# Graph layer on one core: third product on x1 itself, B applied to its result

**Trace summary.** How to read it: one execution, slowest core, us unless ns; L and a number is a source line. 1 busy time by engine, 2 the same in 40 slices (tenths; PEclk the granted TensorE clock), 3 DMA queues, 4 the chain that set the end, 5 groups by cost and what they waited for, 6 DMA issues and landing times.

```text
span 607.0 us, 9928 instructions
## 1 busy us (share of the span) xinstructions
PE 573.1 (94%) x3480; PEld 261.0 (43%) x3480; DVE 359.8 (59%) x628; ACT 264.9 (44%) x459; POOL 274.8 (45%) x396
## 2 busy tenths in 40 slices
PE   5369999999999999999999999999999999999993
PEld 5234455554555554555545454333443233333331
DVE  2988878788787889887879874257650000000035
ACT  2565766566666666675656675121121300000011
POOL 0575766676766666676667677500006000000023
PEclk9689999999999999999999999999999999999997
DMA  8999999999999999999999973569999999999993
GB/s 307 423 418 417 417 417 419 416 418 415 417 418 419 418 418 419 418 419 417 419 417 416 412 276 118 207 247 422 421 421 423 421 420 421 421 421 423 420 421 116
DMA packets 39053, 235.39 MB, mean 388 GB/s; under 512 B 4336, under 2 KB 4720, under 8 KB 15728
## 3 DMA queue, kind: packets, MB, share of 16 engines
q1 hardware_dynamic: 39024, 235.02, 94.6%
HBM read 233.69 MB, written 1.31 MB: 387 GB/s over the span
## 4 chain that ended last, share of the span: by engine, by line
PE 83%; DMA 14%; DVE 2%; ACT 1%; issue 0%; DVEq 0%
PE acc L750 28%; PE acc L810 20%; PE bank_a L718 15%; PE bank_v L718 13%; DMA ring<-in_adj 9%; DMA scratch<-in_adj_rows 4%; PE bank_y L759 2%; PE bank_y L697 1%; DMA ring<-in_x 1%; PE bank_v L851 1%; PE acc L859 1%; PE acc L690 1%; DVE e_ht L585 1%; PE bank_v L690 1%; DVE e_ht L580 1%; ACT e_ht L532 0%
## 5 line engine op out<-in xcount | busy, mean ns | idle before, releaser
L413 POOL COPY scratch<-scratch 32x512 f32<-32x512 f32 x360 | 242.2, 673 | 132.0 <-DVE scratch L600 64.6
L476 ACT COPY scratch<-scratch 32x512 f32<-32x512 f32 x360 | 221.7, 616 | 54.1 <-PE bank_a L718 20.5
L750 PE MATMUL acc<-ring,y_sb 128*64 128x512 f32 x800 | 202.2, 594 | 0.4 <-ACT y_sb L489 0.4
L810 PE MATMUL acc<-ring,scratch 128*64 128x512 f32 x776 | 170.8, 594 | 1.8 <-DMA ring<-in_adj 1.2
L600 DVE STREAM_TRANSPOSE scratch<-ring 128x2048 f32<-128x2048 f32 x60 | 138.6, 2311 | 54.5 <-ACT scratch L476 49.6
L608 DVE COPY scratch<-scratch 32x512 f32<-32x512 f32 x240 | 160.8, 670 | 5.9 <-PE bank_a L718 3.2
L718 PE MATMUL bank_v<-scratch,e_ht 128*64 128x256 f32 x800 | 105.1, 388 | 10.8 <-DVE scratch L608 7.4
L718 PE MATMUL bank_a<-scratch,e_ht 128*64 128x256 f32 x800 | 105.6, 386 | 4.0 <-DMA scratch<-in_adj_rows 4.0
L810 PEld LDWEIGHTS acc<-ring,scratch 128*64 128x64 f32 x776 | 54.2, 137 | 111.4 <-issue 104.0
L718 PEld LDWEIGHTS bank_v<-scratch,e_ht 128*64 128x64 f32 x800 | 57.3, 140 | 75.6 <-issue 48.2
L718 PEld LDWEIGHTS bank_a<-scratch,e_ht 128*64 128x64 f32 x800 | 57.0, 139 | 71.6 <-issue 52.2
(11 more groups left out here) (66 smaller groups left out, 195.8 us busy)
## 6 DMA issues: line engine op xcount, KB each, us to landing
ring<-in_adj SPq DMA_DIRECT2D x177, 1024.0 KB, 13.3
scratch<-in_adj_rows SPq DMA_DIRECT2D x80, 512.0 KB, 9.4
scratch<-in_adj SPq DMA_DIRECT2D x3, 1024.0 KB, 4.8
ring<-in_x SPq DMA_DIRECT2D x1, 1280.0 KB, 5.5
out_rows<-scratch SPq DMA_DIRECT2D x5, 256.0 KB, 2.0
scratch<-in_x SPq DMA_DIRECT2D x1, 1024.0 KB, 4.9
scratch<-in_x SPq DMA_DIRECT2D x1, 256.0 KB, 2.6
columns_sb<-in_columns SPq DMA_DIRECT2D x1, 181.5 KB, 5.3
```

The lines of the kernel that those rows point to most:

```text
L413: last = nc.gpsimd.tensor_copy(quadrant_column(made_unit(n), r, q), quadrant_column(blocks_of(n), q, r))
L476: last = nc.scalar.copy(quadrant_column(made_unit(n), r, q), quadrant_column(blocks_of(n), q, r))
L750: last = pe.matmul(acc[h * D:(h + 1) * D, c, :], y_sb[:, f * D:(f + 1) * D], piece(u, c, f, h), start=first and f == 0, stop=False, skip_g ...
L810: last = pe.matmul(acc[h * D:(h + 1) * D, c, :], weights[:, f * D:(f + 1) * D], early_piece(c, f, h) if early else piece(u, c, f, h), star ...
```

**Starting point.**

| what | value |
| --- | --- |
| time, median of 3 (lowest, highest) | 609.39 us (608.22, 609.86) |
| the profiled execution: its time, its span in the trace | 608.93 us, 607.0 us |
| granted TensorE clock, mean | 0.981 of full speed |
| TensorE matmuls busy, whole span | 573.1 us (94%) |
| TensorE matmuls busy, 450 to 590 us | 139.15 of 140 us |
| VectorE busy, whole span; 450 to 590 us | 359.8 us; 4.53 us |
| memory traffic, 450 to 590 us | 421 GB/s |
| loads of adjacency pieces into the ring; early ones | 177; 3, of 1024 KB |

**Computes.**

```python
# x: 5120x64, adj: 5120x5120, all float32
e = concat(u, i)                     # x plus its rows scaled by diag, times W_u or W_i
h = adj @ (adj.T @ e)                # first and second product
x1 = layernorm(x + layernorm(h) * gamma + beta + x)
# second layer, on X = x1
hid = tanh(concat([X, t], axis=1) @ W1 + b1)      # 128 hidden
u_intra = hid @ W2 + b2
XB = X @ B.T
u_comm = adj @ XB - sum(adj, axis=1) * XB         # third product
out = layernorm(X + u_intra + u_comm)
```

**Patch.** The third product takes x1's rows (`xrow`) as weights, and B is multiplied in when the result is turned into rows (`turn_g`: a matmul with B in place of a transpose). x1 is still turned to columns and multiplied by B for the row-sum term, now in the MLP's stretch and used from the bank. The MLP's second layer gives rows: the tanh result is the weights, W2 streams. VectorE instead of GpSimd builds the base from x1, MLP, b2 and the row-sum term. Four early pieces instead of three, consumed in the second round of panels. For the last chunk TensorE adds the base into the bank by an identity matmul, and VectorE normalises it out of the bank.

```diff
-EARLY = 3
+EARLY = 4
@@ loads
-            for c in [EARLY - 1] + list(range(EARLY - 1)):
+            for c in list(range(MADE_BUFFERS, EARLY)) + list(range(MADE_BUFFERS)):
@@ VectorE, after the batches
             for c in range(CHUNKS):
+                dve.wait_ge(mlp_done, HALVES * (c + 1))
+                nc.vector.tensor_tensor(with_mlp, bank_a[:, :], chunk(xrow, c), ALU.add).then_inc(mlp_added, 1)
+                dve.wait_ge(mlp_added, c + 1)
+                nc.vector.tensor_tensor(rows(with_mlp), rows(with_mlp),
+                                        b2_sb[:, :].unsqueeze(1).to_broadcast([P, ROWS8, D]),
+                                        ALU.add).then_inc(b2_added, 1)
+                dve.wait_ge(xb_ready, c + 1)
+                nc.vector.tensor_tensor(
+                    rows(chunk(base, c)), rows(bank_a[:, :]),
+                    rowsum[:, c * ROWS8:(c + 1) * ROWS8].unsqueeze(2).to_broadcast([P, ROWS8, D]),
+                    ALU.mult).then_inc(xb_scaled, 1)
...
+                nc.vector.tensor_tensor(chunk(base, c), with_mlp, chunk(base, c),
+                                        ALU.subtract).then_inc(base_ready, 1)
...
+            last = (bank_a, bank_v, bank_y)[(CHUNKS - 1) % 3][:, :]
+            dve.wait_ge(u_turned, CHUNKS)
+            dve.wait_ge(z_normed, CHUNKS - 2)
+            inverse_deviations(last, NORMS + CHUNKS - 1, ROWS8)
+            normalise(chunk(base, CHUNKS - 1), last, NORMS + CHUNKS - 1, ROWS8)
@@ TensorE, end of the second product
-                elif part == 7:
-                    turn_x1(0)
-                elif part == 8:
-                    x1_times_b(0)
@@ TensorE, the batches
                 if b > 0:
-                    turn_x1(b)
+                    turn_x1(b - 1)
                     if b < CHUNKS:
                         pe.wait_ge(ht_copied, b + 1)
                         turn_chunk(bank_a, e_ht, CHUNK_ORDER[b], h_turned)
-                    x1_times_b(b)
                 if b < SLOTS:
-                    pe.wait_ge(xb_copied, min(b + 1, 2))
-                    weights = xb_of(CHUNK_ORDER[0], b)
+                    pe.wait_ge(normed, 2 * min(b + 1, 2))
+                    weights = x1_of(CHUNK_ORDER[0], b)
@@ TensorE, the MLP
             def visible(c):
+                if c > 0:
+                    pe.wait_ge(xb_scaled, c)
                 for h in range(HALVES):
                     pe.wait_ge(tanh_ready, HALVES * c + h + 1)
-                    pe.matmul(acc[h * D:(h + 1) * D, c, :], w2_sb, tanh_part(HALVES * c + h),
-                              start=False, stop=False, skip_group_check=True).then_inc(mlp_done, 1)
+                    for t in range(TILES):
+                        at = t * P + h * D
+                        last = pe.matmul(bank_a[:, at:at + D], tanh_part(HALVES * c + h)[:, t * P:(t + 1) * P],
+                                         w2_sb, start=True, stop=True)
+                    last.then_inc(mlp_done, 1)
+
+            def x1_times_b(c):
+                pe.wait_ge(mlp_added, c + 1)
+                times_blocks(bank_a, e_ht, c, bb, xb_ready)
...
                     if step % 2 == 0:
                         visible(step // 2)
                         if step // 2 + 1 < CHUNKS:
                             hidden(step // 2 + 1)
+                    else:
+                        x1_times_b(step // 2)
@@ TensorE, the end
-            def turn_u(c):
...
-                turn_chunk((bank_a, bank_v, bank_y)[c % 3], e_ht, c, u_turned)
+            def turn_g(c):
+                bank = (bank_a, bank_v, bank_y)[c % 3]
+                if c == 0:
+                    pe.wait_ge(base_ready, CHUNKS)
+                if c == CHUNKS - 1:
+                    pe.wait_ge(z_ready, c - 2)
+                    pe.matmul(bank[:, :], ident[:, :], chunk(base, c), start=True, stop=False, skip_group_check=True)
+                    pe.wait_ge(gt_copied, c + 1)
+                    for t in range(TILES):
+                        last = pe.matmul(bank[:, t * P:(t + 1) * P], chunk(g_t, c)[:, t * P:(t + 1) * P], bb,
+                                         start=False, stop=True, skip_group_check=True)
+                    last.then_inc(u_turned, 1)
+                else:
+                    pe.wait_ge(gt_copied, c + 1)
+                    if c >= 3:
+                        pe.wait_ge(z_ready, c - 2)
+                    times_blocks(bank, g_t, c, bb, u_turned)
...
             for k in range(1, CHUNKS - 2):
                 for u in range(SLOTS):
-                    third_of_panel(k, u, xb_of(k, u))
+                    third_of_panel(k, u, x1_of(k, u))
+                    if k == 1:
+                        pe.wait_ge(early_landed[u], 16)
+                        third_product(SLOTS - 1, x1_of(CHUNKS - 2, SLOTS - 1), u, early=True)
...
             for c in range(CHUNKS):
                 pe.wait_ge(landed[SLOTS - 2][c], k * 16 + 16 * (CHUNKS + 1))
-                third_product(SLOTS - 2, xb_of(k, SLOTS - 2), c)
-                if 0 < c <= EARLY:
-                    turn_u(c - 1)
+                third_product(SLOTS - 2, x1_of(k, SLOTS - 2), c)
+                if c > 0:
+                    turn_g(c - 1)
             for c in range(EARLY, CHUNKS):
                 pe.wait_ge(landed[SLOTS - 1][c], k * 16 + 16 * (CHUNKS + 1))
-                third_product(SLOTS - 1, xb_of(k, SLOTS - 1), c)
-                if c > EARLY:
-                    turn_u(c - 1)
-            turn_u(CHUNKS - 1)
+                third_product(SLOTS - 1, x1_of(k, SLOTS - 1), c)
+            turn_g(CHUNKS - 1)
```

More of the change, by code:

```diff
@@ L110, in gnn_kernel @@
         scratch = sb("scratch", [P, BUFFERS * PAIR + 2 * MADE_BUFFERS * UNIT])
-        rowsum = sb("rowsum", [P, GROUPS * HALVES])
         ident = sb("ident", [P, P])
@@ L117, in gnn_kernel @@
         scale = sb("scale", [P, GROUPS * HALVES])
+        rowsum = scale
         b1_t = sb("b1_t", [P, 1])
@@ L153, in gnn_kernel @@
         w_ii = matrices_sb[:, P:2 * P]
-        widths = [P, HIDDEN, D, GROUPS * HALVES, 1, 1, 1]
+        widths = [P, HIDDEN, D, GROUPS * HALVES, 1, 1]
         ends = [sum(widths[:n + 1]) for n in range(len(widths))]
-        bb, w1_sb, w2_sb, diag_sb, w1_t, b1_sb, b2_sb = (columns_sb[:, e - w:e] for w, e in zip(widths, ends))
+        bb, w1_sb, w2_sb, diag_sb, w1_t, b1_sb = (columns_sb[:, e - w:e] for w, e in zip(widths, ends))
         gamma_sb = lines_sb[:, 0:D]
@@ L161, in gnn_kernel @@
         t_sb = lines_sb[:, 2 * D + 4:2 * D + 5]
-        xb = scratch[:, 0:CHUNKS * BANK]
-        work = scratch[:, CHUNKS * BANK:(CHUNKS + 1) * BANK]
-        th = scratch[:, (CHUNKS + 1) * BANK:(CHUNKS + 2) * BANK]
+        b2_sb = lines_sb[:, 2 * D + 5:3 * D + 5]
+        work = scratch[:, 0:BANK]
+        th = scratch[:, BANK:2 * BANK]
+        with_mlp = scratch[:, 2 * BANK:3 * BANK]
+        g_t = ring[:, 0:CHUNKS * BANK]
+        base = e_ht
         xrow_at = BUFFERS * PAIR + UNIT - BANK
         xrow = scratch[:, xrow_at:xrow_at + CHUNKS * BANK]
-        early_at = [BUFFERS * PAIR + (MADE_BUFFERS + v) * UNIT for v in range(MADE_BUFFERS)] + [(CHUNKS + 2) * BANK]
+        early_at = [BUFFERS * PAIR + (MADE_BUFFERS + v) * UNIT for v in range(MADE_BUFFERS)] + [
+            xrow_at - 2 * PIECE, xrow_at - PIECE]
         def norm_part(n, first, width):
@@ L285, in gnn_kernel @@
         x1t_copied = sem("x1t_copied")
-        xb_ready = sem("xb_ready")
-        xb_copied = sem("xb_copied")
         third_done = sem("third_done")
@@ L291, in gnn_kernel @@
         mlp_done = sem("mlp_done")
-        scaled_xb = sem("scaled_xb")
+        mlp_added = sem("mlp_added")
+        b2_added = sem("b2_added")
+        xb_ready = sem("xb_ready")
+        xb_scaled = sem("xb_scaled")
         base_ready = sem("base_ready")
-        ut_copied = sem("ut_copied")
+        gt_copied = sem("gt_copied")
         u_turned = sem("u_turned")
@@ L389, in _ @@
                     sp.wait_ge(normed, NORMS + 1)
-                sp.dma_start(out[:, c * BANK:(c + 1) * BANK], chunk(xrow, c)).then_inc(stored, 16)
+                sp.dma_start(out[:, c * BANK:(c + 1) * BANK], chunk(base, c)).then_inc(stored, 16)
             sp.wait_ge(stored, 16 * CHUNKS)
@@ L427, in _ @@
                                         ALU.add).then_inc(x2_step, 1)
[L429 to L443, removed]
+            pool.wait_ge(base_ready, CHUNKS)
             for c in range(CHUNKS - 1):
@@ L447, in _ @@
                 pool.wait_ge(moments_ready, n + 1)
-                nc.gpsimd.tensor_tensor(rows(chunk(xrow, c)), rows(chunk(xrow, c)),
+                nc.gpsimd.tensor_tensor(rows(chunk(base, c)), rows(chunk(base, c)),
                                         moments(n)[:, 0:2 * ROWS8:2].unsqueeze(2).to_broadcast([P, ROWS8, D]),
@@ L527, in _ @@
                     square_root(1, tiles)
+                    copy_ht(3)
+                    copy_ht(4)
                 else:
@@ L530, in _ @@
                     square_root(2 * b + 1, tiles)
```

(68 more changed lines are left out.)

**Predicted.** TensorE's sum of work was taken to decide: last third product 13 + 2.8 - 6.4 - 3 = 6.4 us later, then 2.5 to 3.5 us less behind it; about 3 us slower, 612.4 us, range 609.2 to 615.4.

**Outcome.** About level: a run takes 0.45% more time than it did.

The changed kernel took 611.9 us (median of 6 runs, 611.13 to 612.97); the kernel before took 609.38 us (6 runs, 608.22 to 610.0). The ratio is 1.0045, 95% interval 1.0033 to 1.0057: slower by 2.5 us between the medians and about 2.7 us by the ratio. The profiled execution took 612.18 us with a span of 610.3 us, at a mean granted clock of 0.985 of full speed.

The account below looks back on a forecast made before the run.

Parts of the forecast that it names:

- TensorE's sum decides, not the queue: From late pass 1 to the end: both nearly equally loaded, relief of the queue alone worth little; queue ends near 591 us.
- The batches: Batches before the MLP: VectorE sets the pace at 10.35 us instead of 11.15; with the earlier start about 6.4 us saved.
- The MLP: MLP stretch: TensorE pays B's product, 1.16 us a chunk, and a second layer of 2.3 instead of 0.86; 13 us more.
- The end of the pass: Before the last third product: four products with B (1.16 us each) instead of three transposes (0.60), 2.8 us more.
- The idle time to be filled: Late in the pass: TensorE's idle time, such as 0.49 us before the last piece, is filled; some 3 us back.
- Behind the last third product: After it, VectorE's work on the chunk before and the last add drop out, B's product is longer: 2.5 to 3.5 us less.
- The way to a faster kernel: MLP second layer: 64-column passes at half the price taken cost 5.8 us less, giving 606.6 us; faster overall had chance 0.12.

**Why the prediction was right.**

The forecast was 3 us slower, 612.4 us; measured were 2.7 us slower by the ratio, and 611.9 us. The way it named was the one taken; that the sum came out so near is in part luck, since its terms miss by more and nearly cancel.

**The main cause.** The change makes the kernel slower because it puts 11.6 us more work on TensorE in the MLP's stretch (27.5 to 39.1 us for the same ten pieces), where TensorE is already busy without a break; what it saves elsewhere is less. With the second layer alone put back to its old form, two matmuls of 512 columns per chunk, the changed kernel took 607.24 us instead of 611.9, under the 609.05 us of the kernel before, timed again beside it. With B's product in that stretch also cut to one tile in four, it took 604.85 us.

**TensorE's sum decides, not the queue: right, more so after than before.** Forecast was that a relief of the queue alone is worth little. Two pieces more on the queue of the changed kernel left its time as it was (612.47 us, interval 611.2 to 614.2 on a base of 609.05); the changed kernel's own last piece lands at about 589 us, and its product starts at 600.3. In the kernel before, two pieces less brought 2.4 of the 5 us that they take: there the two engines were nearly level, with some 2.2 us of TensorE's time lost to the queue.

**The batches: right.** Forecast was that VectorE would set the pace with 9.15 us of norms and two transposes, 10.35 us a batch, and that 6.4 us would be saved with the earlier start. The batch came out at 10.40 us and the saving at 6.1 us, 1.08 ahead of the first third product and 5.05 in the batches. Of the latter, the pace of 10.40 us gave only 0.75 to 0.83 us in each of three batches; the first, where TensorE did not wait for VectorE (9.71 us), gave 1.6 us, and the last, with one transpose less (9.96 us), 1.2 us.

**The MLP: the mechanism right, the size a little high.** B's product was put at 1.16 us and the second layer at 2.3 us a chunk, together 13 us more. In the chain they take 1.09 and 1.93 us, which makes 10.8 us; measured were 11.6 us more. The other 0.75 us is a cost that the sum left out: in five places a third product now comes right behind B's product or the new second layer, and it takes 1.87 us there instead of 1.71 (a pair of third products took 3.58). The forecast took the rate of a short burst of four passes (0.59 us, 0.147 each), too high for sixteen in a row: 0.121 us each.

**The end of the pass: right within a microsecond.** Four products with B in place of three transposes cost 2.6 us (4 x 1.09 less 3 x 0.59), forecast 2.8. The idle time to be filled was put at 3 us; two loads less in the kernel before showed 2.2. The net was +0.7 us instead of -0.2; about 0.3 us of it is again two third products that B's product now stands before.

**Behind the last third product: a little under the range.** 2.5 to 3.5 us were to be saved, since the chunk before and the last add leave the chain; 2.3 were. What left the chain took 4.3 us: 596.62 to 600.27 for the chunk before, and 0.66 for the last add. In its place stand 2.0 us, 602.21 to 604.20, mostly ScalarE's copy of the last chunk and B's product, where before the copy and the transpose ran while VectorE was at work on the chunk before. The identity matmul that adds the base cost little of this: ScalarE's copy, which it was to hide behind, was done at 602.85, the first weights of B's product were loaded from 602.90 and its first pass started at 603.11, so at most 0.2 us.

**The way to a faster kernel: it did not come.** Had the 64-column passes run at half the price taken, 1.15 us a chunk instead of 2.3, the time would have been 606.6 us. They ran at 1.93. The overestimate of the MLP (1.4 us) and those of what would be given back (0.3 us in the batches, 0.9 at the end of the pass, some 0.7 behind it) nearly cancel, so the sum is closer than its terms; nothing in the forecast made that sure.

The Trainium skill says on the page "Trainium Kernel Development and Optimization", section "Performance Expectations", that the busy time of matmuls is a bad measure of how close a kernel is to roofline (the limit that the peak rate sets), because matmuls are pipelined. This case agrees that a busy TensorE can still be losing time: TensorE showed 139.15 of 140 us busy before, and the waits listed for pieces came to 1.2 us, yet taking two loads away ended its last product 2.2 us earlier.

**What to carry to other kernels.**

When two engines are level, price a change on both: here the queue got a piece less and TensorE 11.6 us more in one stretch, and the second decided. Before swapping a matmul's operands to get the other layout, count passes, not multiplications: the same second layer cost 0.86 us as four passes of 512 columns and 1.93 us as sixteen of 64. Work that a layout change moves to TensorE costs its full length where TensorE has no idle time, as in the MLP's stretch here; look first for a stretch where it waits.

**What the runs showed of the hardware.**

A pass is here one recorded matmul instruction; a float32 matmul has two. With float32 weights of 128x128, a pass over 64 columns took 0.121 us in a row of sixteen (1.93 / 16) and one over 128 columns 0.136 us in a row of eight (1.09 / 8), both at a granted clock of 1.00 of full speed: half the columns save about a ninth. The weight load's own record is 0.192 us in both cases. A third product's pass over 512 columns with 64-column weights took 0.215 us (8.58 / 40).

The Trainium skill's page "TensorE: Matmul & The Clock Gate", section "LDWEIGHTS (loading the stationary operand)", has the load's time go by the weights' columns alone, which makes 107 ns for 128 columns and 53 ns for 64, estimates from that page. The trace agrees that the columns count and the rows hardly do: the load's record is 192 ns for 128 rows by 128 columns, 184 ns for 64 by 128 and 137 ns for 128 by 64. It does not agree on the size: the step of 55 ns from 64 to 128 columns is near the Trainium skill's, but each record is some 85 ns longer. How much of the 121 or 136 ns of a pass is the load was not isolated here.
